# Gate-row split moved from VectorE to GpSimd, with head means, residuals and centring reordered

## What was changed

The second `split_rows` is done by GpSimd, with the same eight operations, after the residual of batch 3; VectorE keeps the first. The head means of batch 1 follow the first product, those of batches 5, 6 and 7 stand in stage 2. `centre(1)` follows the weights of the reconstruction, `centre(7)` moves from stage 4 to stage 2, `residual(5)` goes ahead of `head_rs(0)`, and the last centrings and residuals wait until an addition of `post_b` is done (`x1_sb`). On TensorE unit 1's exponents and scores go ahead of `state(0)` and `factor(0)`, and `qf(0)` follows unit 1's product.

```diff
--- before.py
+++ after.py
@@ -486,13 +486,28 @@
                 pool.tensor_tensor(SS[:, b, 6], SS[:, b, 4], neghalf[:, 0:NC], ALU.pow).then_inc(l_rs, 1)
 
 
+            def split_rows(g):
+
+                pool.wait_ge(row_step, 8 * g + 8)
+                ns = 2 * NS * g
+                pool.tensor_copy(MHL[:, g, 0], NM[0:GH, g]).then_inc(split, 1)
+                pool.tensor_copy(GHL[:, g, 0], G[0:GH, g]).then_inc(split, 1)
+                pool.wait_ge(split, ns + 2)
+                pool.tensor_tensor(RES[:, 0], NM[0:GH, g], MHL[:, g, 0], ALU.subtract).then_inc(res_step, 1)
+                pool.tensor_tensor(RES[:, 1], G[0:GH, g], GHL[:, g, 0], ALU.subtract).then_inc(res_step, 1)
+                pool.wait_ge(res_step, 2 * g + 2)
+                pool.tensor_copy(MHL[:, g, 1], RES[:, 0]).then_inc(split, 1)
+                pool.tensor_copy(GHL[:, g, 1], RES[:, 1]).then_inc(split, 1)
+                pool.wait_ge(split, ns + 4)
+                pool.tensor_tensor(MHL[:, g, 2], RES[:, 0], MHL[:, g, 1], ALU.subtract).then_inc(split, 1)
+                pool.tensor_tensor(GHL[:, g, 2], RES[:, 1], GHL[:, g, 1], ALU.subtract).then_inc(split, 1)
+
             ev(0)
-            centre(1)
             ev(1)
-
             pool.wait_ge(q_sb, NT)
             pool.wait_ge(vec_in, 16 * NVEC)
             recon_weight()
+            centre(1)
             centre(2)
             for b in range(NB):
                 pool.wait_ge(s_ps, NC * b + NC)
@@ -503,22 +518,24 @@
                         centre(3)
                     residual(2 * b + 1)
                     if b == 1:
+                        split_rows(1)
                         centre(4)
                 if b == 2:
                     centre(5)
                     residual(4)
+                    residual(5)
                     head_rs(0)
                     ev(4)
-                    residual(5)
+                    pool.wait_ge(x1_sb, 1)
                     centre(6)
+                    centre(7)
                 if b >= 3:
                     head_rs(b - 2)
                     if b + 2 < NB:
                         ev(b + 2)
                     lnrs(b - 3)
-                    if b == 4:
-                        centre(7)
                     if b < 5:
+                        pool.wait_ge(x1_sb, b - 1)
                         residual(b + 3)
                 if 4 <= b < NB - 1:
                     norm(b - 4)
@@ -1069,12 +1086,13 @@
             gates(6)
             gates(7)
             args(1, 0)
+            args(1, 1)
+            scores(1)
             state(0)
             factor(0)
-            args(1, 1)
             for v in range(NT):
                 b, c = divmod(v, NC)
-                if v + 1 < NT:
+                if 1 <= v < NT - 1:
                     scores(v + 1)
                 if v == 4:
                     rows_transposes(1)
@@ -1309,7 +1327,6 @@
             split_rows(0)
             token_cols(0)
             head_means(0)
-            head_means(1)
 
             def qf(b):
                 dve.wait_ge(f_ps, b + 1)
@@ -1444,24 +1461,26 @@
             for b in range(NB):
                 cmul(NC * b)
                 if b == 0:
+                    head_means(1)
                     gate_rows_a(1)
-                    qf(0)
-                    head_means(2)
                 if b == 1:
                     gate_rows_b(1)
                 if b == 2:
-                    split_rows(1)
+                    head_means(5)
                 if b >= 3:
                     post_b(b - 3)
                 if b >= 4:
                     lnorm(b - 4)
                 cmul(NC * b + 1)
                 if b == 0:
+                    qf(0)
+                    head_means(2)
                     head_means(3)
                 if b == 1:
                     gate_rows_c(1)
                 if b == 2:
                     token_cols(1)
+                    head_means(6)
                 if b >= 2:
                     post_a(b - 2)
                 if b >= 3:
@@ -1472,9 +1491,8 @@
                     unit_mu()
                 if b == 1:
                     head_means(4)
-                    head_means(5)
-                if 2 <= b < 4:
-                    head_means(b + 4)
+                if b == 2:
+                    head_means(7)
             post_a(NB - 2)
             post_b(NB - 3)
             lnorm(NB - 4)
```

## The program it belongs to

```python
q = layernorm(x); k = v = ctx                       # 8 heads of 32
itilde, ftilde = gates(concat(q, k, v))             # one input and one forget gate per head and token
csum = cumsum(log_sigmoid(ftilde))
Dt = tril(csum_i - csum_j) + itilde_j               # 256 x 256 per head
max_d = Dt.max(-1); Dm = exp(Dt - max_d)
C = (q @ k.T) * Dm / TAU
h = C @ v / (maximum(abs(C.sum(-1)), exp(-max_d)) + 1e-6)
x = x + (headnorm(h) * gn_w + gn_b)                 # mean and variance over each head's 32
xn = layernorm(layernorm(x)) ; logits = unit(xn) * scale @ unit(mu)
dispatch, combine = softmax over tokens, softmax over 256 slots
out = x + combine @ (gelu((dispatch.T @ xn) @ w1 + b1) @ w2 + b2)
```

## Where the time went without the edit

| | |
|---|---|
| time, median of 3 runs | 182.72 us (182.20 to 183.21) |
| profiled execution, its own time | 182.44 us |
| span of its records | 180.7 us |
| busy: PE / DVE / ACT / POOL | 160.3 / 140.4 / 96.7 / 88.8 us |
| chain that ended last | PE 41%, DVE 37%, issue 7% |
| L475, POOL inverse root of 128x16 | 8 times, mean 2935 ns |
| L436, POOL `residual` 128x512 | 8 times, mean 1430 ns |
| `cmul` of unit 0 / 1 / 2 starts at | 30.57 / 35.56 / 40.02 us |
| `cmul` of unit 4 / 5 / 6 / 7 / 8 starts at | 49.38 / 54.66 / 58.20 / 62.55 / 68.09 us |

### Its profile

How to read it: one execution, slowest core, us unless ns; L and a number is a source line. 1 busy time by engine, 2 the same in 40 slices (tenths; PEclk the granted TensorE clock), 3 DMA queues, 4 the chain that set the end, 5 groups by cost and what they waited for, 6 DMA issues and landing times.

```text
span 180.7 us, 4468 instructions
## 1 busy us (share of the span) xinstructions
PE 160.3 (89%) x1651; PEld 118.1 (65%) x1651; DVE 140.4 (78%) x352; ACT 96.7 (53%) x247; POOL 88.8 (49%) x126
## 2 busy tenths in 40 slices
PE   6978999898977996999999967899799998699992
PEld 2455576565755673767678945789688887376681
DVE  6669999799999899999999987967825842455642
ACT  8736852546642653566676469788848862400000
POOL 5554358498454975599595981761424500000000
PEclk9999999999999997899999999999999999999999
DMA  4899590000110000000000900000000000003324
GB/s 128 248 293 351 128 201 19 1 10 4 30 35 11 3 6 7 0 5 4 4 0 12 224 4 0 4 0 0 0 0 4 2 0 4 0 0 119 117 83 150
DMA packets 14101, 9.97 MB, mean 55 GB/s; under 512 B 5480, under 2 KB 14064, under 8 KB 14080
## 3 DMA queue, kind: packets, MB, share of 16 engines
q1 hardware_dynamic: 14080, 9.69, 19.7%
HBM read 7.39 MB, written 2.10 MB: 53 GB/s over the span
## 4 chain that ended last, share of the span: by engine, by line
PE 41%; DVE 37%; issue 7%; ACT 4%; POOL 3%; SPq 3%; DMA 2%; ACTq 0%; DVEq 0%; POOLq 0%
PE PS L1149 8%; PE PS L1030 7%; DVE D L1328 5%; PE PS L1137 4%; PE PS L982 4%; DVE W L1328 4%; DVE NRM L1358 3%; DVE QKT L1394 3%; DMA X<-in_x 2%; PE PS L1120 2%; DVE VM L1181 2%; DVE ST L1371 2%; POOL SM L475 2%; DVE QKT L1387 2%; DVE VM L1186 2%
## 5 line engine op out<-in xcount | busy, mean ns | idle before, releaser
L475 POOL TENSOR_TENSOR SM<-SM,neghalf 128x16 f32<-128x16 f32 x8 | 23.5, 2935 | 11.9 <-DVE SM L1350 11.9
L982 PE MATMUL PS<-MU,QKT 128*128 128x256 f32 x64 | 15.3, 381 | 0.7 <-ACT QKT L665 0.6
L613 ACT ACTIVATE W<-PS 128x512 f32<-128x512 f32 x16 | 9.6, 598 | 11.5 <-PE PS L856 11.1
L613 ACT ACTIVATE D<-PS 128x512 f32<-128x512 f32 x16 | 9.5, 596 | 10.9 <-PE PS L856 7.4
L891 PE MATMUL PS<-QKT 32*128 32x128 f32 x256 | 11.8, 298 | 3.9 <-DVE D L1328 2.5
L1149 PE MATMUL PS<-QKT,VE 128*128 128x256 f32 x64 | 14.6, 384 | 0.0
L891 PEld LDWEIGHTS PS<-QKT 32*128 32x128 f32 x256 | 8.6, 185 | 8.5 <-DVE D L1328 4.9
L377 POOL TENSOR_TENSOR VE<-C,VM 128x248 f32<-128x248 f32 x16 | 10.2, 657 | 7.8 <-DVE VM L1191 5.4
L1149 PEld LDWEIGHTS PS<-QKT,VE 128*128 128x128 f32 x64 | 11.9, 190 | 2.7 <-DVE QKT L1525 1.2
L982 PEld LDWEIGHTS PS<-MU,QKT 128*128 128x128 f32 x64 | 11.8, 190 | 2.6 <-issue 1.1
L1535 DVE SCALAR_TENSOR_TENSOR QKT<-PS,RCI,Q 128x256 f32<-128x256 f32 x16 | 7.0, 479 | 7.9 <-PE PS L1149 7.9
(11 more groups left out here) (188 smaller groups left out, 436.1 us busy)
## 6 DMA issues: line engine op xcount, KB each, us to landing
X<-in_x SPq DMA_DIRECT2D x8, 256.0 KB, 4.1
C<-in_ctx SPq DMA_DIRECT2D x16, 128.0 KB, 3.8
W<-in_L_ffn_w SPq DMA_DIRECT2D x4, 512.0 KB, 7.4
out<-QKT SPq DMA_DIRECT2D x7, 256.0 KB, 2.1
MROW<-MHL SPq DMA_DIRECT2D x18, 4.0 KB
MU<-in_L_ffn_mu SPq DMA_DIRECT2D x1, 256.0 KB, 5.9
GROW<-GHL SPq DMA_DIRECT2D x16, 6.0 KB
B2R<-in_L_ffn_b SPq DMA_DIRECT2D x16, 16.0 KB, 1.7
```

The source lines that it names most:

```text
L475: pool.tensor_tensor(SM[:, u, 4], SM[:, u, 3], neghalf[:], ALU.pow).then_inc(gn_rs, 1)
L613: act.activation(DEC[b % 2][:, c, half:H:2, :], PS[:, arg_bank(v, half), :].rearrange("p (h i) -> p h i", h=HPC), ACT.Exp).then_inc(dec_sb, 1)
L982: mm = pe.matmul(PS[:, 1, c * ES:(c + 1) * ES], XNT[:, b % 2, k, c * P:(c + 1) * P], MU[:, k], start=(k == 0), stop=(k == DC - 1))
```

## Timing with the edit

New time over old: 0.9945, so faster.

The changed kernel takes 181.57 us (median of 20 runs, 180.92 to 182.48) against 182.59 us for the kernel before (20 runs); the ratio is 0.9945, with a 95% interval of 0.9929 to 0.9960. It is faster, by 1.0 us where 3.5 were forecast; 181.57 lies at the upper edge of the range (177.4 to 181.6).

The account below looks back on a forecast made before the run. VectorE was taken to set the pace. Unit 7's product 2.0 us earlier, plus batch 7's head means (1.45 us) gone from stage 3, put unit 8's about 3.5 us earlier, a lead kept: 179.2 us, range 177.4 to 181.6.

Parts of the forecast that it names:

- VectorE bounds this part: Around the change VectorE sets the pace; TensorE waits 1.05 us for VectorE's product ahead of unit 5's scores.
- The split takes 4.1 us off VectorE: Between the two products of batch 2 VectorE does only the gate-row split, 4.1 us, which the change takes off it.
- The head means only move: Those of batch 5 leave stage 1, those of batch 7 leave stage 3; both land in stage 2.
- GpSimd becomes the limit for the first NRM: First post step: GpSimd's inverse root ready at about 59.1 us; VectorE idles over 2 us, NRM starts some 0.7 us earlier.
- The rival forecast: GpSimd's 32x256 casts and subtractions take 1.1 us each, split 9 us, lead eaten: 183.8 us; slower by over 0.5%: 0.07.
- The addition falls from 1.65 to 0.7 us: Addition after the first NRM: without a GpSimd residual beside it, 0.7 us instead of 1.65.
- NRM falls to 0.7: First NRM without a residual beside it: 0.7 us instead of 1.1; with the addition, unit 7's product starts 2.0 us earlier.
- The lead stays past unit 8: Unit 8's product starts about 3.5 us earlier; to the FFN VectorE and TensorE are nearly full, so this lead stays.
- Ahead of unit 2 nothing is gained: Unit 1's product comes 2 us earlier, but VectorE's work up to unit 2 is the same: no gain.

## Looking back

### Why the prediction was right in direction and wrong in size

The kernel became 1.0 us faster (182.59 to 181.57 us) where 3.5 were forecast. The main cause is that VectorE and GpSimd stand in each other's way, and that the forecast, apart from one pair of operations, priced VectorE's operations as if they kept their lengths in the new places. Below, a unit is half a batch, its product is the VectorE operation `cmul`, the head means are the sums over each head's values, and a residual is GpSimd's addition of the bias to `x`. With GpSimd's residuals replaced by inverse roots of about the same length that touch little memory, the new order and the old one took 176.77 and 180.03 us: the change is worth 3.3 us when the residuals collide with nothing, and 1.0 us when they do. That 3.3 is close to the 3.5 forecast is partly luck: in those two traces the lead at unit 8's product is 2.6 us and not 3.5, and 0.5 of it comes from ahead of unit 2 and another 0.8 us from past unit 8, where the forecast had nothing. The residuals cost the kernel before 2.4 us (68.00 - 65.63 us from the first token columns to unit 15's product) and the changed one 4.7 us (66.94 - 62.22).

Step by step:

- *VectorE bounds this part: held in the main.* With the residuals of batches 1 to 3 replaced, VectorE's gate rows lost 2.3 us and the path (first token columns to unit 15's product) 1.6; with those of batches 4 and 5 replaced, the head means lost 1.9 us and the path 1.0. The rest went into waits of VectorE for TensorE and for GpSimd's inverse root.
- *The split takes 4.1 us off VectorE: mis-sized.* With the split back on VectorE and the rest of the change kept, it took 2.55 us, since almost no GpSimd work ran beside it, and the kernel took 182.44 us. About 1.6 of the 4.1 us was already collision, with a centring and a residual. On GpSimd the split itself lengthens head means: those of batches 4 and 5 took 0.62 + 0.53 and 0.42 + 0.47 us in their last two steps, where 0.24 + 0.17 us is their length when alone, which is 1.2 us together.
- *The head means only move: the step that failed.* It put what they meet in their new places at nothing. Those of batch 6, which now stand beside two residuals in a row, took 2.16 us for a step of 0.24. So VectorE began unit 6's product at 58.40 us and ended it at 59.6, not at 56.7. This collision costs 1.0 us of the time: with the residuals of batches 4 and 5 alone replaced, the kernel took 180.65 us.
- *GpSimd becomes the limit for the first NRM (the multiplication by the inverse root): wrong way round.* Its queue was free at 55.99 us, where 56.2 was worked out, but the inverse root began at 57.10 because the head means had held VectorE up. It ended at 60.0, and NRM began at 60.05 us against 59.85 before (counted from the first token columns, 0.1 us earlier) instead of 0.7 earlier. Only with the residuals of batches 4 and 5 replaced did the forecast picture appear: VectorE then waited 1.27 us for the root. The rival forecast, casts and subtractions of 1.1 us each on GpSimd, didn't come about either: they took 0.39 and 0.66 us, and the split 4.3. (By its own terms it adds 9 - 4.8 = 4.2 us to 179.2, which is 183.4 and not 183.8.)
- *The addition falls from 1.65 to 0.7 us: right (0.69). NRM falls to 0.7: wrong, it stayed at 1.10.* A GpSimd multiplication still ran beside it (`ev(4)`, 59.98 to 60.59 us), as one had in the kernel before (59.78 to 60.40); where none runs, NRM takes 0.68 us. Unit 7's product came 0.8 us earlier and unit 8's 1.45 (1.0 and 1.7 counted from the first token columns), where 2.0 and 3.5 were forecast.
- *The gate rows of group 1: a term that was left out.* In the kernel before, the residual of batch 1 (40.20 to 41.47 us) ran beside unit 2's product (40.02 to 41.24), which reads PSUM and took its usual 1.22 us. In the changed one the product ends at 40.61 and the residual begins at 40.65, so that it meets the first gate-row operation, which takes 1.55 us. The residuals behind it meet the others; the three took 3.85 us against 1.82 before. Unit 3's product came 1.4 us later than in the kernel before. With the residuals of batches 1 to 3 replaced the kernel took 180.41 us. Up to unit 4's product the loss was made good, as the head means of batch 5 had left (1.55 us) and a `tensor_scalar` of the gate rows that had met a residual (1.18 us) now met none (0.28).
- *The lead stays past unit 8: wrong.* The residuals of batches 6 and 7 now start when the addition ends, which puts them beside the normalisation: 1.90 and 1.89 us instead of 0.88 and 1.57. From unit 8 to unit 15 the changed kernel takes 27.91 us, the one before 27.26.
- *Ahead of unit 2 nothing is gained: too low.* It gained 0.9 us (12.67 to 11.79). Some 0.4 of it is a collision that went away: with the residuals replaced, the kernel before took 12.25 us for this part and the changed one 11.78.

So the balance of the four stretches (up to the products of units 2, 4, 8 and 15) is -0.9, +0.3, -1.1 and +0.65 us, together -1.06 us. TensorE's clock is no visible part of it. In the profiled execution of the changed kernel it was granted 0.50 to 0.55 of full speed from 60 to 63 us, the lower of its two levels (1.2 GHz), after TensorE had stood idle 1.38 us for VectorE. But the kernel before had such a stretch too, 0.50 from 70 to 73 us, and it was as long: 0.79 over 60 to 68 us in the one and 0.86 over 68 to 80 us in the other come to the same loss. VectorE worked from unit 7's product to unit 8's with no idle time. And of the 20 executions of the changed kernel five with a mean clock of 0.989 or 0.990 took 181.13 to 181.62 us, no longer than the 14 with 0.998 or more (180.92 to 182.12); the one at 0.980 took 182.48.

The Trainium skill, in "SBUF — State Buffer", section "Who interferes with whom", says that a VectorE instruction with two SBUF inputs contends with a GpSimd instruction that reads SBUF, and that copies and `tensor_scalar` in a two-port mode contend with GpSimd as well, while `tensor_reduce` never does. This case's traces agree on all three kinds: the two-input step went from 0.24 to 2.16 us, the `tensor_scalar` beside GpSimd's split from 0.17 to 0.53, and the pairs of reductions of the head means stayed at 0.72 to 0.74 us everywhere. `cmul`, with one input in PSUM, stayed at 1.20 to 1.23 us. The same section has the pair held "for the whole instruction"; here the blocked operation stood through two residuals one after the other (a single one of 2087 ns). And by the rule a GpSimd inverse root, which reads SBUF too, would block as well; the measurement says otherwise for 128x16, beside which the same two-input step took 0.24 us. Why the inverse root is different, no run shows.

### What to carry to other kernels

Before work is moved from VectorE to GpSimd, list for both engines what runs beside what after the move, and price each VectorE operation with two SBUF inputs, and each cast or `tensor_scalar` within SBUF, that falls beside an elementwise GpSimd operation at the time until that operation, or the row of them, ends. The length that an operation has in the trace may hold a collision already (4.1 us for a split that takes 2.55 alone), so take the shortest record of its shape as its price. Products with a PSUM operand, reductions and waits are the places to put GpSimd's large additions beside.

### What the runs showed of the hardware that was not expected

A blocked VectorE operation can miss the gap between two back-to-back GpSimd operations: one that takes 153 ns unblocked took 2087 ns in the changed kernel, through the end of the first residual and up to that of the second (53.50 to 55.99 us). It doesn't always: the third gate-row operation began at 43.24 us beside the first of two residuals (42.63 to 44.28) and ended at 44.55, well before the second did at 45.69. An inverse root of 128x16 on GpSimd holds that engine for 2.92 us, but the VectorE operations that ran beside it kept their lengths to within 0.05 us (0.24 and 0.29 us for the pair that took 2.16 beside residuals). With all residuals replaced by small inverse roots (128x6) of about equal length the changed kernel took 176.77 us instead of 181.57, 4.8 us less (4.5 by the ratios to the kernel before).
